# Parameter loads in three groups, split over two issuing engines, in an audio tower on one core

**Profile.** How to read it: one execution, slowest core, us unless ns; L and a number is a source line. 1 busy time by engine, 2 the same in 40 slices (tenths; PEclk the granted TensorE clock), 3 DMA queues, 4 the chain that set the end, 5 groups by cost and what they waited for, 6 DMA issues and landing times.

```text
span 2720.7 us, 46473 instructions
## 1 busy us (share of the span) xinstructions
PE 2467.2 (91%) x14824; PEld 1336.1 (49%) x14825; DVE 1287.4 (47%) x3529; ACT 1301.9 (48%) x2015; POOL 175.1 (6%) x206
## 2 busy tenths in 40 slices
PE   3999999999999999999999999999999772989960
PEld 1444444444444444444444444444444442989960
DVE  2454444555445554445444554544554444553341
ACT  1556665555555555555555555555554210323310
POOL 2000000000000000000000000000000004042221
PEclk7999999999999999999999999999999755999985
DMA  5000000000000000000000000000000015122212
GB/s 160 6 5 9 5 5 6 5 5 5 5 5 5 5 5 5 5 7 7 5 5 5 5 5 5 5 5 5 5 0 1 1 36 156 35 77 67 65 50 64
DMA packets 59572, 58.25 MB, mean 21 GB/s; under 512 B 12136, under 2 KB 55240, under 8 KB 59408
## 3 DMA queue, kind: packets, MB, share of 16 engines
q1 hardware_dynamic: 53392, 45.19, 6.2%
q0 software_dynamic: 6144, 12.59, 1.7%
HBM read 36.21 MB, written 21.53 MB: 21 GB/s over the span
## 4 chain that ended last, share of the span: by engine, by line
issue 82%; PE 11%; POOL 2%; DVE 1%; SPq 1%; DMA 1%; POOLq 0%; DVEq 0%; ACT 0%
PE ps_r L1304 4%; PE ps_l L1294 2%; PE ps_l L1295 2%; PE ps_y L1294 2%; PE ps_y L1295 1%; POOL pool L503 1%; SPq L417 0%; DMA pool<-in_w 0%; PE ps_a L1268 0%; PE ps_v L1284 0%; SPq L418 0%; POOL pool L468 0%; PE ps_v L1285 0%; POOL trs L479 0%; DMA pool<-yu_dram,src 0%
## 5 line engine op out<-in xcount | busy, mean ns | idle before, releaser
L1131 PE MATMUL ps_y<-pool 128*128 128x500 f32 (+2 forms) x3262 | 1436.3, 572 | 0.0
L1131 PEld LDWEIGHTS ps_y<-pool 128*128 128x128 f32 x3262 | 563.4, 191 | 535.2 <-issue 504.7
L539 ACT ACTIVATE pool<-ps_y 128x500 f32<-128x500 f32 (+1 forms) x521 | 305.7, 587 | 898.5 <-PE ps_y L1131 898.5
L698 DVE TENSOR_TENSOR pool<-pool,ps_r 128x1000 f32<-128x1000 f32 x262 | 313.1, 1195 | 372.7 <-PE ps_r L1160 371.6
L543 ACT ACTIVATE pool<-pool,aff_sb 128x1000 f32<-128x1000 f32 (+2 forms) x330 | 332.8, 1030 | 23.7 <-DVE pool L698 23.7
L540 ACT ACTIVATE pool<-ps_y 128x500 f32<-128x500 f32 (+1 forms) x521 | 303.2, 582 | 0.0
L659 DVE TENSOR_SCALAR pool<-ps_v 128x125 f32<-128x125 f32 (+1 forms) x165 | 48.9, 312 | 375.9 <-PE ps_v L1145 374.8
L479 POOL TENSOR_TENSOR trs<-tv,mhalf 128x1 f32<-128x1 f32 x64 | 35.3, 551 | 2180.4 <-DVE tv L713 2180.4
L1160 PEld LDWEIGHTS ps_r<-pool,select_sb 32*128 32x128 bf16 x2084 | 60.5, 92 | 215.6 <-issue 161.9
L533 ACT ACTIVATE pool<-ps_l,aff_sb 128x1000 f32<-128x1000 f32 x128 | 151.4, 1183 | 7.1 <-PE ps_r L1094 6.5
L1094 PE MATMUL ps_l<-pool 20*128 20x500 f32 x512 | 145.4, 645 | 9.8 <-ACT pool L533 8.5
(11 more groups left out here) (248 smaller groups left out, 2543.7 us busy)
## 6 DMA issues: line engine op xcount, KB each, us to landing
pool<-in_xt SPq DMA_DIRECT2D x480, 19.5 KB
xs_dram<-zrow SPq DMA_DIRECT2D x31, 192.0 KB, 2.9
pool<-xs_dram SPq DMA_DIRECT2D x62, 96.0 KB, 1.9
pool<-in_w SPq DMA_DIRECT2D x8, 576.0 KB
yc_dram<-pool SPq DMA_DIRECT2D x34, 96.0 KB
pool<-in_w SPq DMA_DIRECT2D x8, 384.0 KB
out_dram<-h SPq DMA_DIRECT2D x8, 372.0 KB
yu_dram<-pool SPq DMA_DIRECT2D x28, 96.0 KB
```

Of the source, the lines that this page charges most:

```text
L539: nc.scalar.activation(sq[:, s % 4, 0:n], ps_y[:, bank, 0:n], ACT.Square).then_inc(sq_done, 1)
L698: tt(y, y, ps_r[:, :, 0:N], ALU.mult).then_inc(norm_done, 1)
L1131: last = mm(ps_y[:, bank, at_s:at_s + n].rearrange("p (b q) -> p b q", b=2), wcv[:, TAP0[layer] + k, :], row, start=(k == 0), stop=(k == l ...
```

**Timings so far.**

| what | value |
|---|---|
| median of three runs | 2722.82 us (2720.32 to 2722.99) |
| the profiled execution's own time | 2722.51 us |
| its span in the trace | 2720.7 us |
| PE busy | 2467.2 us (91%) |
| DVE busy | 1287.4 us (47%) |
| ACT busy | 1301.9 us (48%) |
| POOL busy | 175.1 us (6%) |
| first matmul (line 1049) | 20.86 us |
| centring on DVE (lines 631 to 633: 2.36, 0.18 and 2.42 us) | 21.81 to 26.83 us |
| first convolution of the first turn (line 1131) | 59.56 us |

**Task.**

```python
def _L0_tok_ref(x, ...):
    CONVS = [(128, 10, 5)] + [(128, 3, 2)] * 4 + [(128, 2, 2)] * 2
    h = x[:, None, :]
    for w, g, b, s in zip(conv_ws, ln_gs, ln_bs, strides):
        h = _conv1d(h, w, s)
        h = jnp.swapaxes(h, -2, -1)
        h = _fp32_layernorm(h, g, b)
        h = jnp.swapaxes(h, -2, -1)
        h = jax.nn.gelu(h, approximate=False)
    h = jnp.swapaxes(h, 1, 2)
    norm_h = _fp32_layernorm(h, fln_g, fln_b)
    return norm_h @ proj_w + proj_b
...
    h = _L0_tok_ref(x, ...)
    h = h + _L0_attn_ref(_layernorm(h, axis=-1), ...)
    h = h + _L0_ffn_ref(_layernorm(h, axis=-1), ...)
```

**Modification.** The one semaphore of the parameter loads becomes three, with 5, 8 and 20 loads. SyncE issues group a, then the first pair's samples, then group b. ScalarE issues group c before its first wait. Each engine waits for a group where it first uses it; VectorE computes the samples' chain before it centres the taps.

```diff
--- before.py
+++ after.py
@@ -224,7 +224,9 @@
         h2_flat = h2[:].rearrange("p j n -> p (j n)")
         lg_flat = lg[:].rearrange("p j n -> p (j n)")
 
-        load_w = sem("load_w")
+        load_a = sem("load_a")
+        load_b = sem("load_b")
+        load_c = sem("load_c")
         load_x = sem("load_x")
         inited = sem("inited")
         xin_inited = sem("xin_inited")
@@ -315,7 +317,7 @@
         BITS = 27
         STEPS = 11
         EARLY = 12
-        N_WLOADS = 33
+        N_LOADS_A, N_LOADS_B, N_LOADS_C = 5, 8, 20
         OLD = DEPTH - 1
 
         def att_count(p):
@@ -369,21 +371,8 @@
 
         @block.sync
         def _(sp):
-            for dst, src in [(id_sb[:], ident), (onesq_sb[:], onesq), (gmask_sb, gmask), (rmask_sb[:], rmask),
-                             (vmask_sb[:], vmask), (ones_pp[:], ones), (center_sb, center), (amask_sb[:], amask),
-                             (valid_sb[:], valid), (bmask_sb[:], bmask),
-                             (tri_sb[:], tri), (iota_sb[:], iota), (ids_sb[:], ids),
-                             (select_f, select), (select0_f, select0), (partm_sb[:], partm), (wcv[:, 0:TAP0[7], :], wc), (wcv[:, TAP0[7], :], ident),
-                             (w0_sb[:], w0), (aff_sb[:], aff),
-                             (projw_sb[:], projw), (projb_sb[:], projb.partition_broadcast(P)),
-                             (wqkv_sb[:, 0, :], wqkv[0:P, :]), (wqkv_sb[0:CB, 1, :], wqkv[P:C2, :]),
-                             (bq_sb[:, 0:1], bq[0:P, :]), (bq_sb[0:CB, 1:2], bq[P:C2, :]),
-                             (bkv_sb[:], bkv.partition_broadcast(P)), (wproj_sb[:, 0, :], wproj[0:P, :]),
-                             (wproj_sb[0:CB, 1, :], wproj[P:C2, :]), (bproj_sb[:], bproj.partition_broadcast(P)),
-                             (wr_sb[:, 0, :], wr[0:P, :]), (wr_sb[0:CB, 1, :], wr[P:C2, :]),
-                             (br_sb[:], br.partition_broadcast(P))]:
-                sp.dma_start(dst, src).then_inc(load_w, 16)
-            sp.dma_start(b2_sb[:].rearrange("p e n -> p (e n)"), b2.partition_broadcast(P)).then_inc(small_load, 16)
+            for dst, src in [(id_sb[:], ident), (center_sb, center), (w0_sb[:], w0), (gmask_sb, gmask), (rmask_sb[:], rmask)]:
+                sp.dma_start(dst, src).then_inc(load_a, 16)
 
 
 
@@ -401,6 +390,10 @@
 
             sp.wait_ge(xin_inited, 1)
             load_pair(0)
+            for dst, src in [(vmask_sb[:], vmask), (partm_sb[:], partm), (select0_f, select0), (aff_sb[:], aff),
+                             (wcv[:, 0:TAP0[7], :], wc), (wcv[:, TAP0[7], :], ident), (onesq_sb[:], onesq), (select_f, select)]:
+                sp.dma_start(dst, src).then_inc(load_b, 16)
+            sp.dma_start(b2_sb[:].rearrange("p e n -> p (e n)"), b2.partition_broadcast(P)).then_inc(small_load, 16)
             sp.wait_ge(inited, 1)
 
             for c in range(0, TILES, 2):
@@ -572,9 +565,21 @@
                     elif what == "att":
                         attention(i - DEPTH, k)
 
-            act.wait_ge(load_w, 16 * N_WLOADS)
+            for dst, src in [(projw_sb[:], projw), (projb_sb[:], projb.partition_broadcast(P)),
+                             (wqkv_sb[:, 0, :], wqkv[0:P, :]), (wqkv_sb[0:CB, 1, :], wqkv[P:C2, :]),
+                             (bq_sb[:, 0:1], bq[0:P, :]), (bq_sb[0:CB, 1:2], bq[P:C2, :]),
+                             (bkv_sb[:], bkv.partition_broadcast(P)), (wproj_sb[:, 0, :], wproj[0:P, :]),
+                             (wproj_sb[0:CB, 1, :], wproj[P:C2, :]), (bproj_sb[:], bproj.partition_broadcast(P)),
+                             (wr_sb[:, 0, :], wr[0:P, :]), (wr_sb[0:CB, 1, :], wr[P:C2, :]),
+                             (br_sb[:], br.partition_broadcast(P)), (ones_pp[:], ones), (amask_sb[:], amask),
+                             (valid_sb[:], valid), (bmask_sb[:], bmask), (tri_sb[:], tri), (iota_sb[:], iota),
+                             (ids_sb[:], ids)]:
+                nc.scalar.dma_start(dst, src).then_inc(load_c, 16)
+            act.wait_ge(load_b, 16 * N_LOADS_B)
+            act.wait_ge(inited, 1)
             for k in range(4):
                 l0_tile(0, k)
+            act.wait_ge(load_c, 16 * N_LOADS_C)
             body(0, with_old=False, with_att=False)
             with act.Fori(0, DEPTH - 1) as j:
                 body(j + 1, with_att=False)
@@ -621,17 +626,10 @@
                 dve.wait_ge(dve_seq, base + links[0])
 
 
-            dve.wait_ge(inited, 1)
-            dve.wait_ge(load_w, 16 * N_WLOADS)
+            link(nc.vector.memset(w0c, 0.0))
+            dve.wait_ge(load_a, 16 * N_LOADS_A)
             for q in range(2):
                 nc.vector.memset(spare(), 0.0).then_inc(att_sb[q], 1)
-            nc.vector.tensor_copy(select_sb[:], select_f)
-            nc.vector.tensor_copy(select0_sb[:], select0_f)
-            nc.vector.memset(w0c, 0.0)
-            link(nc.vector.tensor_reduce(wmean[:], wcv[:], AX_X, ALU.add))
-            link(nc.vector.tensor_scalar(wmean[:], wmean[:], 1.0 / C, None, ALU.mult))
-            nc.vector.tensor_tensor(wcv[:], wcv[:], wmean[:].unsqueeze(2).to_broadcast([P, NTAP, C]),
-                                    ALU.subtract).then_inc(w_center, 1)
             dve.wait_ge(w0_ps, 1)
             w0_rows = w0c.rearrange("p (g n) -> p g n", g=4)
             for u in range(2):
@@ -644,7 +642,6 @@
             for u in range(2):
                 last = nc.vector.tensor_scalar(w0r[:, u, :], w0t, rmask_sb[:, u:u + 1], None, ALU.mult)
             last.then_inc(w0_done, 1)
-            LINK0 = links[0]
             ATT_LINKS = 7
 
             stt, ts, tt = nc.vector.scalar_tensor_tensor, nc.vector.tensor_scalar, nc.vector.tensor_tensor
@@ -765,8 +762,18 @@
 
             dve.wait_ge(load_x, 16 * XLOADS)
             samples(0, "z")
+            dve.wait_ge(load_b, 16 * N_LOADS_B)
+            nc.vector.tensor_copy(select0_sb[:], select0_f)
             group_rstd(None, 0)
             samples(0, "pbc")
+            nc.vector.tensor_copy(select_sb[:], select_f)
+            link(nc.vector.tensor_reduce(wmean[:], wcv[:], AX_X, ALU.add))
+            link(nc.vector.tensor_scalar(wmean[:], wmean[:], 1.0 / C, None, ALU.mult))
+            nc.vector.tensor_tensor(wcv[:], wcv[:], wmean[:].unsqueeze(2).to_broadcast([P, NTAP, C]),
+                                    ALU.subtract).then_inc(w_center, 1)
+            dve.wait_ge(load_c, 16 * N_LOADS_C)
+            dve.wait_ge(inited, 1)
+            LINK0 = links[0]
             body(0, with_old=False, with_att=False)
             with dve.Fori(0, DEPTH - 1) as j:
                 body(j + 1, with_att=False)
@@ -1044,7 +1051,7 @@
         @block.tensor
         def _(pe):
             mm = nc.tensor.matmul
-            pe.wait_ge(load_w, 16 * N_WLOADS)
+            pe.wait_ge(load_a, 16 * N_LOADS_A)
 
             last = mm(ps_a[:, 0:TAPS0], center_sb, w0_sb[:], start=True, stop=True)
             last.then_inc(w0_ps, 1)
@@ -1052,8 +1059,6 @@
             mm(ps_a[:, 0:P], w0c, w0c, start=True, stop=True)
             mm(ps_a[:, P:2 * P], w0c, id_sb[:], start=True, stop=True).then_inc(w0_ps, 1)
             pe.wait_ge(w0_done, 2)
-            pe.wait_ge(w_center, 1)
-            pe.wait_ge(inited, 1)
 
             def samples(i, what, G=None):
                 if what == "z":
@@ -1225,10 +1230,15 @@
                     elif what in ("z", "pbc"):
                         samples(i + 1, what)
 
-            for what in ("z", "var", "pbc"):
-                samples(0, what)
+            samples(0, "z")
+            pe.wait_ge(load_b, 16 * N_LOADS_B)
+            samples(0, "var")
+            samples(0, "pbc")
             for k in range(4):
                 l0_tile(0, k)
+            pe.wait_ge(w_center, 1)
+            pe.wait_ge(inited, 1)
+            pe.wait_ge(load_c, 16 * N_LOADS_C)
             body(0, with_old=False, with_att=False)
             with pe.Fori(0, DEPTH - 1) as j:
                 body(j + 1, with_att=False)
```

**Outcome.** Run time went down by 0.56%.

The changed kernel took 2706.30 us, median of six runs (2704.92 to 2710.06), beside 2721.84 us for the kernel before in the same comparison (six runs, 2720.32 to 2722.99): 15.5 us less. The ratio is 0.9944, with a 95% interval of 0.9931 to 0.9957, or 12 to 19 us. The profiled execution took 2705.02 us; its span is 2703.2 us, against 2720.7 us before.

What follows compares the result with a forecast made beforehand. The start chain, held until the last of 33 parameter loads lands, was taken as the bound. Its terms gave 15.5 to 17.5 us; 15 us off 2722.8 made 2708 us, range 2703.5 to 2715.

Steps and rivals of the forecast that it cites:

- TensorE is 90% busy to the end: From the first convolution at 59.56 us TensorE is 90% busy, so the chain's gain comes off the whole span.
- Only the first 60 us count, and what the start gains comes off the span.: The change acts only on the first 60 us; one chain runs to the first convolution, and its gain shortens the span.
- The samples' product goes from 29.81 to 12.3 us.: Samples' issues end near 9.7 us and land 2.6 us later; their first product starts near 12.3 us, not 29.81.
- said to be done at 10 us: First layer's weights without centring: about 4 us, from about 6 us on, done at 10 us.
- Group b gates the variance, somewhere between 17.1 and 19 us, by the landing of the 1 MB of `wc`.: Variance at 17.0 us unless group b is late: `wc` lands at 17.1, perhaps 19 us with ScalarE's loads beside it.
- Behind the variance the chain runs at its old pace.: The variance's gain against 34.52 us, 15.5 to 17.5 us, is taken as the chain's gain.
- The centring is off the path, beside the first layer's tiles.: The 5.0 us centring leaves the first layer's weights chain and runs beside the 16.6 us of the first layer's tiles.
- Samples first is what the order is for.: Only five loads stand ahead of the samples: first issue at about 3.4 us, landing near 12.3 us.
- ScalarE's twenty loads: ScalarE's loads beside group b perhaps delay it to 19 us; their traffic might also delay the second pair's samples.
- The strongest way to end slower,: Both queues slow to one shared issue rate, traffic delays group b and second pair's samples: near 2729 us; slower 0.02.
- its own terms: Variance at 17.0 us, or 17.1 to perhaps 19 with group b late, against 34.52: a gain of 15.5 to 17.5 us.

**Why the prediction was right.**

The main cause of the measured 15.5 us is that the chain from the first computation to the first convolution, which TensorE must wait for and which nothing later repays, starts earlier: the first convolution moved from 59.56 to 44.40 us, 15.16 us. TensorE is busy in 9 tenths of each slice through the turns (up to 2108 us on the page), and they carry the lead: 16.0 us at the second and at the fifth pair, 14.4 us at the last one. That TensorE is 90% busy to the end, as the prediction had it, holds as an average alone: behind the turns its slices fall to 7 and 2 tenths.

- *Only the first 60 us count, and what the start gains comes off the span.* Right. The first convolution came at 44.40 us in the changed kernel, at 45.21 with all loads on SyncE, at 52.33 with the centring put back, at 52.60 with the samples issued behind group b, and at 56.44 with the old loads and the centring moved, against 59.56 before; the times were 2706.3, 2707.9, 2715.0, 2712.8 and 2718.9 us, against about 2722. The third and fourth stand the other way round from their starts; their starts are 0.3 us apart, and their times' intervals overlap.
- *The samples' product goes from 29.81 to 12.3 us.* It went to 13.19. The term that made the difference is the samples' landing, 3.5 us after their last issue and not 2.6. Two more terms were off without a price: group a released TensorE at 7.85 us, not 6, and with it the first layer's weights, said to be done at 10 us, were done at 11.96 us. With the same order of loads and ScalarE issuing nothing, group a released TensorE at 4.46 us. The last of its loads, 1 KB, took 5.2 us from issue to landing beside ScalarE's loads and 1.8 us without them. This delay cost nothing in the changed kernel, since the samples gated the product. The Trainium skill ("DMA: Bandwidth & Descriptors", section "Issuing engines are not separate DMA queues") says that transfers of all issuing engines run on the same 16 DMA engines and interleave, so that a second issuer saves only issue time; these two landings agree with it.
- *Group b gates the variance, somewhere between 17.1 and 19 us, by the landing of the 1 MB of `wc`.* The group landed at 18.4 us, but by another load. `wc` was issued at 11.53 us and landed 4.9 us later, at 16.4; the last to land was `select` (256 KB, issued at 12.95 us), which the variance doesn't read. It held the variance back by 0.3 us only, since VectorE's product ended at 18.17 us. With all loads on SyncE the same load held it back by 2.25 us (17.02 to 19.27). The time of the gate was right, and what it was made of was not.
- *Behind the variance the chain runs at its old pace.* The prediction took this for granted, and 0.9 us were lost there. The lead was 16.62 us at the samples' product (29.81 to 13.19), 16.06 at the variance (34.52 to 18.46) and 15.16 at the first convolution. The variance's eight matmuls took 0.62 us each from start to end in the changed kernel and 0.37 us in the kernel before, so that VectorE's next instruction started 1.99 us behind the variance's start and not 1.11.
- *The centring is off the path, beside the first layer's tiles.* Right, and shown from both sides. With the new loads and the centring put back ahead of the samples' product, the first convolution came at 52.33 us and the kernel took 2714.95 us: half of the gain was gone. With the old loads and only the centring moved, the convolution came at 56.44 us and the kernel took 2718.87 us. Apart, the two parts move the convolution by 7.2 us (loads) and 3.1 us (order of the computation); together by 15.2, 4.8 us more than their sum. Each alone uncovers the other's gate: with the old loads the samples land at 26.46 us, and with the centring first VectorE idles 7.43 us, until 19.38 us, for the group of loads that the new order puts late. The taps themselves had landed by 16.8 us; `select`, on the same semaphore, ended the wait.
- *Samples first is what the order is for.* With the samples issued behind group b instead of ahead of it the first convolution came at 52.60 us and the kernel took 2712.82 us.
- *ScalarE's twenty loads* were in the prediction only as a danger of traffic. Their use is elsewhere: with all loads on SyncE the second pair's samples were issued from 45.2 us instead of 35.95 us, TensorE waited 2.34 us for them, and the lead in the turns was 12.1 us instead of 16.0. From the eighth pair on the two kernels were 2.3 us apart (12.1 against 14.4), and their medians differ by 1.5 us, which the intervals don't resolve; what ScalarE's share is worth in the measured time stays open.
- *The strongest way to end slower,* both queues at one shared issue rate, did not come: SyncE's 16 sample issues took 6.23 us instead of 5.92.

The forecast was 2708 us, of a gain of 15 us. It took 15 where its own terms gave 15.5 to 17.5; the convolution moved by 15.2, under all of them, because of the 0.9 us lost in the variance. So the mechanism was right, and that the number came within 2 us was in part luck. The lead was 14.4 us in the last turn, 15.2 us at GpSimd's first scattered store of the routing (2258.16 to 2242.95 us) and 17.5 us between the ends of the two profiled spans; the medians give 15.5 us. What happens between these points was not traced further.

**What to carry to other kernels.**

Where a kernel starts with one semaphore for all its loads, list what the first chain reads, in order of use, and issue in that order; then move every computation that the chain doesn't read (here the centring) behind it, because each of the two steps alone runs into the gate that the other removes. Make the groups by their readers: a load that nobody needs yet doesn't belong on the semaphore of one that is waited for. Here `select` ended the wait for group b 1.6 us (with the centring first, 2.6 us) after the last of the taps had landed; a kernel without it in the group was not run. A second issuing engine saves the first one's issue time. Here that was of use only for the second pair's samples, which waited in that queue, and the small loads of the start landed later for it. Look at the second transfer of a stream too, not only at the first.

**What the runs showed of the hardware that was not expected.**

**A VectorE instruction held until GpSimd's fill ends.** The two 128x128 `tensor_scalar` of the first layer's weights took 0.48 us together in the kernel before, with GpSimd idle. With them beside GpSimd's fill of 128x4016, which ran from 8.36 to 11.81 us, they took 4.33, 0.94, 1.37 and 1.34 us in four kernels, started at 7.63, 11.02, 10.58 and 10.61 us, and in all four ended at 11.95 to 11.96 us. In the kernel with all loads on SyncE this, and not a load, released the samples' product at 12.01 us; it cost nothing there, since the variance waited for group b until 19.27 us. The Trainium skill ("SBUF — State Buffer", section "Who interferes with whom") says that VectorE's two-port modes, which `tensor_scalar` can enter, and GpSimd share a port pair of which one holds the whole and the other blocks; the common end agrees with it. The same weights' copy out of PSUM (line 641), beside the same fill, took 0.29 us as before. VectorE's instruction issued at 7.63 us also did not get through at 8.4 us, between two fills.

**The clock at the start, and a step of 1.6 us.** The first twelve convolution matmuls took 7.19 us in the kernel before and 6.35 us in the changed one, which is the 0.84 us by which the lead grew from 15.16 to 16.00. By the view of stretches (us, busy time of the engines with counts, granted clock, DMA share, GB/s), the kernel before entered them at half clock, 0.50 (1.2 of 2.4 GHz):

```profile
55.00:60.00 5.00, 2.62 (x13) 0.95 (x10) 0.00 (x0) 2.56 (x3) 0.00 (x0) 0.50 0.00 0
60.00:65.00 5.00, 5.00 (x9) 2.07 (x9) 0.00 (x0) 2.69 (x4) 0.00 (x0) 0.66 0.00 0
```

The same view of the changed kernel has 1.00 there, although its first matmuls started 0.83 us apart, as those before did, and 0.42 us apart only from 46.8 us on. The slow matmuls of its variance (0.62 us each against 0.37) have 1.00 beside them as well. So at the start of this program the granted clock of the view doesn't tell the rate of the matmuls. The view also has a dip between the samples of the seventh and the eighth pair, behind a wait of 1.75 us:

```profile
40.00:45.00 5.00, 2.62 (x13) 1.02 (x10) 0.00 (x0) 2.72 (x3) 0.00 (x0) 1.00 0.20 40
45.00:50.00 5.00, 5.00 (x11) 2.19 (x10) 0.00 (x0) 2.87 (x4) 0.00 (x0) 1.00 0.00 0
...
360.00:365.00 5.00, 5.00 (x19) 2.01 (x18) 1.63 (x2) 1.59 (x3) 0.00 (x0) 0.66 0.00 0
```

In its timeline the six matmuls behind that wait took 4.11 us:

```profile
358.93 0.40 PE L1165 MATMUL ps_r<-pool,select_sb 32*128 32x125 bf16 x8 [1.75 <-DVE pool L676]
359.26 4.11 PE L1136 MATMUL ps_y<-pool 128*128 128x500 f32 x6
```

The kernel before made the same wait in the same turn, kept 1.00 and took 2.79 us. These 1.3 us, and some more in the next matmuls, are the step by which the changed kernel's lead falls from 16.0 to 14.4 us. The kernel with the new loads and the centring ahead of the samples' product has the same step (8.1 to 6.5), the others don't. Why the clock falls at that wait in two kernels and in four not was not tried.
